# Attention scores of one batch on 64-row array tiles, operands buffered by half batch

### What does this kernel compute?

```python
q = (layernorm(x) @ wq.T) ; k = (ctx @ wk.T) ; v = (ctx @ wv.T)      # 16 heads of 8
attn = softmax(einsum('bhnd,bhmd->bhnm', q, k) * 8 ** -0.5)
x = x + (einsum('bhnm,bhmd->bhnd', attn, v) merged) @ wo.T + bo
r = layernorm(x)                                                     # then per row one expert:
e = argmax(r @ centroids.T)
x = x + r + relu(layernorm(r) * g[e] + b[e] @ W1[e] + b1[e]) @ W2[e] + b2[e]
```

### What was edited?

The 16 heads are divided by quads between the upper and the lower 64 array rows (8 rows for each dimension: six products and two of zeros). A score matmul now covers one head on 64 rows, with 100 columns, so a batch has 192 of them where it had 96 of 200 columns, and each still has a weight load of 128 columns of its own. In a unit the matmuls of the first two blocks alternate between the two row tiles and go to different banks; the third block's four go to one row tile alone. `ks` and `qs` hold half a batch's key tiles each, and both are written once per half: 24 operand DMAs in a batch where there were 18 (each of the `qs` DMAs now takes both sides). Values (`va`) and context (`ctx_s`) are kept once, not twice; the context is loaded in three chunks, and a batch's last values are computed at its own start. The key chunks are 512, 512 and 420 columns. The jobs beside the units and VectorE's order of them change (V2, K0, K1, V0, O, K2, T, V1, Q, R0, R1, R2; keys one batch ahead, not two), each `take_values` also waits until the old values were used and signals through one more small memset, and the score bound is taken in the last batch. TensorE's loop body is one batch.

```diff
-KCH = [(0, 482), (482, 482), (964, 480)]
+KCH = [(0, 512), (512, 512), (1024, 420)]
 KC = len(KCH)
 VCH = 4
+FREED_BY = (5, 10, 15)
+V_READY, VCOPIES = (1, 2, 4), 4
 HP = H // 2
 VW = 2 * HD + 1
 UNITS = 16
 UB = 3
 TERMS = [(0, 0), (0, 1), (0, 2), (1, 0), (1, 1), (2, 0)]
 SIDES = 2
-DR = len(TERMS)
-ROWS = SIDES * HD * DR
-RT = ROWS // SIDES
+RT = P // SIDES
+DR = RT // HD
+HJ = H // SIDES
+HT = KT // 2
+HALF = HT * P
+HALVES = [(0, HALF), (HALF, M - HALF)]
...
 def side_of(h):
-    return h % SIDES, h // SIDES
+    return h // 4 % SIDES, h // 8 * 4 + h % 4
...
-JOBS = ["V0", "V1", "V2", "K0", "K1", "K2", "O", "T", "Q", "R0", "R1", "R2"]
-PREPARE = ["K0", "K1", "K2", "T", "Q"]
-SLOT = {"V0": 0, "V1": 1, "V2": 2, "B0": 3, "B1": 5, "K0": 3, "K1": 5, "K2": 7, "O": 8.5, "T": 10, "Q": 11,
-        "R0": 12.5, "R1": 13.5, "R2": 14.5}
-FIRST_SLOT = {"K0a": 0, "K1a": 2, "K2a": 3.5, "Ta": 5, "Qa": 6, "V0": 7, "V1": 8, "V2": 9, "K0": 10, "K1": 12, "K2": 13.5,
-              "T": 14.5, "Q": 15}
-EARLY_BANK = {"K0": 0, "K1": 1, "K2": 2, "V0": 3, "V1": 4, "V2": 5}
+JOBS = ["V2", "K0", "K1", "V0", "O", "K2", "T", "V1", "Q", "R0", "R1", "R2"]
+SLOT = {"V2": 0, "K0": 1, "K1": 3, "V0": 5, "O": 7, "K2": 9, "T": 10, "V1": 11, "Q": 12, "R0": 13, "R1": 14, "R2": 15,
+        "B0": 1, "B1": 3}
...
-        ks = [cut([ROWS, HP, MPAD], BF16) for _ in range(2)]
-        qs = [cut([ROWS, HP, 2 * N], BF16) for _ in range(2)]
+        ks = [cut([P, HJ, HALF], BF16) for _ in range(2)]
+        qs = [cut([P, HJ, N], BF16) for _ in range(2)]
         kparts = [cut([D, 3, M], BF16) for _ in range(2)]
         qparts = [cut([D, 3, N], BF16) for _ in range(2)]
         krest = [cut([D, KCH[0][1]]) for _ in range(KC)]
-        ctx_s = [cut([D, M]) for _ in range(2)]
-        va = [cut([P, KT, HP, VW]) for _ in range(2)]
+        ctx_s = cut([D, M])
+        va = cut([P, KT, HP, VW])
         probs = [cut([P, UB, 4 * N]) for _ in range(PSLOTS)]
...
+            def operands(kb, par, h):
+                m0, mn = HALVES[h]
                 for r, (part, _) in enumerate(TERMS):
-                    sp.dma_start(ks[par][r:ROWS:DR, :, 0:M], kparts[par][:, part, :]).then_inc(ks_loaded[par], 16)
+                    sp.dma_start(ks[h][r:P:DR, :, 0:mn], kparts[par][:, part, m0:m0 + mn]).then_inc(ks_loaded[h], 16)
                 sp.wait_ge(q_split, kb + 1)
                 for r, (_, part) in enumerate(TERMS):
-                    for side in range(SIDES):
-                        sp.dma_start(qs[par][side * RT + r:(side + 1) * RT:DR, :, side * N:(side + 1) * N],
-                                     qparts[par][side * HD * HP:(side + 1) * HD * HP, part, :]).then_inc(qs_loaded[par], 16)
-            operands(0, 0, False)
-            context(2, 0, job(0, "V2", "before") + 1)
+                    sp.dma_start(qs[h][r:P:DR, :, :], qparts[par][:, part, :]).then_inc(qs_loaded[h], 16)
+            def batch(b, other, kind):
+                sp.wait_ge(aux_ps, job(b, "V2", kind) + 1)
+                context(b + 1, 2)
+                sp.wait_ge(k_split, b * KC + (KC + 2))
+                for side in range(SIDES):
+                    sp.wait_ge(sc_ps[side], b * UNITS + (2 * UNITS + UNITS // 2))
+                operands(b + 1, other, 0)
+                if kind != "late":
+                    sp.wait_ge(aux_ps, job(b, "V0", kind) + 1)
+                    context(b + 2, 0)
+                    sp.wait_ge(aux_ps, job(b, "V1", kind) + 1)
+                    context(b + 2, 1)
+                sp.wait_ge(k_split, b * KC + 2 * KC)
+                for side in range(SIDES):
+                    sp.wait_ge(sc_ps[side], (b + 3) * UNITS)
+                operands(b + 1, other, 1)
...
@@ -486,7 +508,8 @@
             def exponentials(b):
                 for u in range(UNITS):
-                    act.wait_ge(sc_ps, b * UNITS + (u + 1 + 2 * UNITS))
+                    for side in range(SIDES):
+                        act.wait_ge(sc_ps[side], b * UNITS + (u + 1 + 2 * UNITS))
                     act.wait_ge(pv_done, b * UNITS + u + 1)
...
+            def take_values(kb, j, n, bank=AUX_BANK):
                 t0 = j * VCH
                 whole = VCH if j < KT // VCH - 1 else VCH - 1
                 dve.wait_ge(aux_ps, n + 1)
+                if not isinstance(kb, int) or kb:
+                    dve.wait_ge(pv_done, kb * UNITS + (PSLOTS - UNITS + FREED_BY[j] + 1))
                 ins = nc.vector.tensor_copy(
-                    va[par][:, t0:t0 + whole, :, 0:VW - 1],
-                    ps[:, bank, 0:whole * D].rearrange("m (t p d) -> m t p d", t=whole, p=HP))
-                if whole == VCH:
-                    ins.then_inc(aux_free, 1)
-                else:
-                    ins.then_inc(v_part, 1)
-                    nc.vector.tensor_copy(va[par][0:LAST, KT - 1, :, 0:VW - 1],
+                    va[:, t0:t0 + whole, :, 0:VW - 1],
+                    ps[:, bank, 0:whole * D].rearrange("m (t p d) -> m t p d", t=whole, p=HP)).then_inc(v_done, 1)
+                if whole < VCH:
+                    dve.wait_ge(v_done, kb * VCOPIES + V_READY[j] - 1)
+                    nc.vector.tensor_copy(va[0:LAST, KT - 1, :, 0:VW - 1],
                                           ps[0:LAST, bank, whole * D:VCH * D].rearrange("m (p d) -> m p d", p=HP))\
-                        .then_inc(aux_free, 1)
+                        .then_inc(v_done, 1)
+                dve.wait_ge(v_done, kb * VCOPIES + V_READY[j])
+                nc.vector.memset(credit[0:1, 8:9], 0.0).then_inc(aux_free, 1)
...
+            def score(bank, t, quad, c):
+                side, j = side_of(4 * quad + c)
+                rows = slice(side * RT, (side + 1) * RT)
+                return nc.tensor.matmul(ps[:, bank, c * N:(c + 1) * N], ks[t // HT][rows, j, t % HT * P:(t % HT + 1) * P],
+                                        qs[t // HT][rows, j, :], start=True, stop=True)
+            def scores(b, u, fresh):
+                if u % (UNITS // 2) == 0:
+                    h = u // (UNITS // 2)
+                    pe.wait_ge(ks_loaded[h], b * (len(TERMS) * 16) + len(TERMS) * 16)
+                    pe.wait_ge(qs_loaded[h], b * (len(TERMS) * 16) + len(TERMS) * 16)
                 if not fresh:
                     pe.wait_ge(exp_done, b * UNITS + u - 1)
-                for k in range(UB):
-                    t, quad = divmod(UB * u + k, 4)
-                    for i in range(2):
-                        p = 2 * quad + i
-                        last = nc.tensor.matmul(ps[:, UB * (u % 2) + k, i * 2 * N:(i + 1) * 2 * N],
-                                                ks[par][:, p, t * P:(t + 1) * P], qs[par][:, p, :],
-                                                start=True, stop=True)
-                last.then_inc(sc_ps, 1)
-            def weigh(b, par, u, alone):
+                r = UB * (u % 2)
+                t0, q0 = divmod(UB * u, 4)
+                t1, q1 = divmod(UB * u + 1, 4)
+                t2, q2 = divmod(UB * u + 2, 4)
+                for c in range(4):
+                    score(r, t0, q0, c)
+                    ins = score(r + 1, t1, q1, c)
+                ins.then_inc(sc_ps[q1 % SIDES], 1)
+                for c in range(4):
+                    ins = score(r + 2, t2, q2, c)
+                ins.then_inc(sc_ps[q2 % SIDES], 1)
...
-            batch(0, 0, 0, "first")
-            with pe.Fori(0, B // 2 - 2) as i:
-                batch(i * 2 + 1, i, 1, "middle")
-                batch(i * 2 + 2, i + 1, 0, "middle")
-            batch(B - 3, B // 2 - 2, 1, "middle")
-            batch(B - 2, B // 2 - 1, 0, "late")
-            batch(B - 1, B // 2 - 1, 1, "last")
+                scores(0, u, True)
+            batch(0, "first")
+            with pe.Fori(1, B - 2) as b:
+                batch(b, "middle")
+            batch(B - 2, "late")
+            batch(B - 1, "last")
```

More of the change, by code:

```diff
@@ L61, in by_side @@
         side, j = side_of(h)
-        new[:, side * HD * HP + j:(side + 1) * HD * HP:HP] = wT[:, h * HD:(h + 1) * HD]
+        new[:, side * RT + j:(side + 1) * RT:HJ] = wT[:, h * HD:(h + 1) * HD]
     return new
@@ L282, in _ @@
         def _(pool):
[L284 to L290, removed]
+            nc.gpsimd.memset(va[:, 0:KT - 1, :, VW - 1:VW], 1.0).then_inc(pads_done, 1)
+            nc.gpsimd.memset(va[:, KT - 1, :, :], 0.0).then_inc(zeroed, 1)
+            pool.wait_ge(zeroed, 1)
+            nc.gpsimd.memset(va[0:LAST, KT - 1, :, VW - 1:VW], 1.0).then_inc(pads_done, 1)
+            nc.gpsimd.memset(ks[1].rearrange("r j m -> r (j m)").bitcast(F32), 0.0).then_inc(pads_done, 1)
             pool.wait_ge(consts_ready, 4)
@@ L343, in finish_rows, with batch @@
                 store_rows(b, b, par, before)
-            prepare(0, 0)
+            def batch(b, other, rows_before, queries):
+                last_part(b + 1, other, 0)
+                last_part(b + 1, other, 1)
+                if queries:
+                    query_norm(b + 2)
+                if rows_before is not None:
```

(149 more changed lines are left out.)

137 lines of the change are left out of this document (52 added, 85 removed).

### Where does the old version spend its time?

How to read it: one execution, slowest core, us unless ns; L and a number is a source line. 1 busy time by engine, 2 the same in 40 slices (tenths; PEclk the granted TensorE clock), 3 DMA queues, 4 the chain that set the end, 5 groups by cost and what they waited for, 6 DMA issues and landing times.

```text
span 1033.9 us, 31254 instructions
## 1 busy us (share of the span) xinstructions
PE 915.6 (89%) x11171; PEld 652.3 (63%) x11172; DVE 668.6 (65%) x1794; ACT 609.7 (59%) x642; POOL 278.5 (27%) x462
## 2 busy tenths in 40 slices
PE   3799999999999999999999999999999999954993
PEld 2466666666666666666666666666666666634883
DVE  5367777777777777777777777777777777442331
ACT  0456666666666666666666666666666666731551
POOL 2112222222222222222222222222222222121664
PEclk8799999999999999999999999999999999975997
DMA  6577444445555554455444444555555444223771
GB/s 174 128 177 224 113 109 110 110 106 121 124 124 124 124 124 106 114 123 118 112 108 111 109 108 110 124 124 124 124 124 121 110 114 97 69 66 105 218 203 39
DMA packets 81105, 126.01 MB, mean 122 GB/s; under 512 B 35170, under 2 KB 46637, under 8 KB 80940
## 3 DMA queue, kind: packets, MB, share of 16 engines
q1 hardware_dynamic: 76204, 117.27, 47.6%
q0 software_dynamic: 3136, 5.08, 1.8%
q10 hardware_dynamic: 1728, 3.18, 1.1%
HBM read 41.37 MB, written 8.68 MB: 48 GB/s over the span
## 4 chain that ended last, share of the span: by engine, by line
PE 39%; DVE 36%; issue 11%; POOL 7%; SPq 4%; DVEq 2%; DMA 2%; POOLq 0%; ACT 0%; ACTq 0%
PE ps L1066 14%; PE ps L1047 8%; PE ps L1004 6%; DVE arena L613 6%; DVE arena L608 6%; PE ps L985 4%; DVE arena L656 4%; POOL out_x L381 3%; DVE arena L652 3%; DVE arena L662 2%; PE ps L1013 2%; DVE arena L651 2%; DVE kmax L617 2%; POOL r_rstd L315 2%; SPq L423 1%
## 5 line engine op out<-in xcount | busy, mean ns | idle before, releaser
L493 ACT ACTIVATE arena<-ps 128x1200 f32<-128x1200 f32 x512 | 571.8, 1169 | 338.1 <-PE ps L1047 337.9
L1047 PE MATMUL ps<-arena 96*128 96x200 bf16 x3072 | 309.9, 251 | 11.3 <-DMA arena<-arena 10.6
L1047 PEld LDWEIGHTS ps<-arena 96*128 96x128 bf16 x3072 | 265.2, 99 | 84.6 <-issue 63.7
L1066 PE MATMUL ps<-arena 128*17 128x200 f32 x6144 | 316.0, 338 | 0.0
L301 POOL TENSOR_TENSOR arena<-arena 128x482 bf16<-128x482 f32 (+1 forms) x96 | 105.9, 1103 | 419.4 <-DVE arena L616 419.4
L1066 PEld LDWEIGHTS ps<-arena 128*17 128x17 f32 x6144 | 155.3, 97 | 92.0 <-issue 21.6
L985 PE MATMUL ps<-arena,wk_s 128*128 128x482 f32 (+1 forms) x192 | 104.9, 631 | 13.8 <-DVE arena L613 7.6
L624 DVE COPY arena<-ps 128x512 f32<-128x512 f32 (+1 forms) x96 | 62.3, 649 | 78.4 <-PE ps L1004 74.9
L1004 PE MATMUL ps<-wv_s,arena 128*128 128x128 f32 (+1 forms) x768 | 111.0, 285 | 0.0
L1004 PEld LDWEIGHTS ps<-wv_s,arena 128*128 128x128 f32 (+1 forms) x768 | 91.8, 187 | 14.7 <-DVE arena L624 10.4
L608 DVE CAST arena<-ps 128x482 bf16<-128x482 f32 (+1 forms) x96 | 63.2, 659 | 35.9 <-PE ps L985 21.2
(11 more groups left out here) (108 smaller groups left out, 691.8 us busy)
## 6 DMA issues: line engine op xcount, KB each, us to landing
arena<-arena SPq DMA_DIRECT2D x192, 361.0 KB, 6.8
arena<-in_ctxT SPq DMA_DIRECT2D x32, 722.0 KB, 4.1
arena<-arena SPq DMA_DIRECT2D x384, 12.5 KB
arena<-in_pack SPq DMA_DIRECT2D x20, 259.0 KB, 2.7
arena<-y_dram SPq DMA_DIRECT2D x32, 128.5 KB, 2.8
arena<-in_pack ACTq DMA_DIRECT2D x12, 259.0 KB, 3.4
y_dram<-pad_s SPq DMA_DIRECT2D x8, 385.5 KB, 5.0
w_s<-in_w SPq DMA_DIRECT2D x1, 2048.0 KB, 8.4
```

The costliest lines, as they stand in the source:

```text
L493: nc.scalar.activation(probs[u % PSLOTS], ps[:, r:r + UB, 0:4 * N], ACT.Exp, scale=SCALE)\
L1047: last = nc.tensor.matmul(ps[:, UB * (u % 2) + k, i * 2 * N:(i + 1) * 2 * N], ks[par][:, p, t * P:(t + 1) * P], qs[par][:, p, :], start=Tr ...
L1066: last = nc.tensor.matmul(ps[q:q + VW, O_BANK, c:c + 2 * N], va[par][:, t, p, :], probs[u % PSLOTS][:, k, i * 2 * N:(i + 1) * 2 * N], star ...
```

### How fast was the old version?

| what | before |
|---|---|
| median of three runs | 1035.54 us (1035.34 to 1036.17) |
| profiled execution, its own time | 1035.79 us |
| span of the profile | 1033.9 us |
| TensorE matmuls busy | 915.6 us (89%), 11171 instructions |
| TensorE weight loads busy | 652.3 us (63%) |
| VectorE busy | 668.6 us (65%) |
| ScalarE busy | 609.7 us (59%) |
| GpSimd busy | 278.5 us (27%) |
| DMA, mean | 122 GB/s, 81105 packets |
| chain that ended last | PE 39%, DVE 36%, issue 11%, POOL 7%, SPq 4% |

### What happened to the run time?

Slower: a run takes 11.1% more time than it did.

The changed kernel takes 1150.11 us (median; 1146.99 to 1152.96) where the kernel before takes 1035.44 us: a ratio of 1.1105, 95% interval 1.1076 to 1.1135, slower. The span of the profile is 1148.4 us where it was 1033.9. Between the first output job (88.1 us into the span, before 87.1) and the last (1039.4, before 925.1) lie 951.3 us where 838.0 lay, so 113 of the 115 us are lost in the batch loop: a batch takes 31.3 us in the median, where it took 27.6.

A forecast was written before the change was run, and what follows sets the result against it. TensorE was taken to set the pace, with VectorE's ordered work close behind. From 1035.5 us, 56 in the batch loop (1.8 a batch over 31) and 4 at the start came off, giving 975 us, 80% range 935 to 1045.

The forecast's parts named there:

- TensorE sets the pace, with VectorE close behind.: Batch loop before: TensorE busy 94.85 of 100 us and pacing it, VectorE's ordered work close behind at 72.79.
- The saving on the scores, 2.4 us a batch.: Score matmuls: two units fall from 1.14 us to 0.80 to 0.88, about 0.3 us saved eight times a batch.
- the floor of half of 95 ns: Score matmuls: one turn, a concurrent pair or a single matmul, cannot take less than half of the old 95 ns.
- 0.6 us of new waits.: Batch loop: half-operand DMAs and VectorE's more rigid order give back 0.6 us, leaving 1.8 us less per batch.
- The SP queue as a limit.: SP queue: issuing key, query and context DMAs takes 20.8 to 23.6 us per batch; halves wait for old halves' scoring.
- The start, 4 us less.: Kernel start: only one half is needed, 10 to 11 us of DMA issue instead of 14.2, about 4 us less.
- The strongest way to slower: weight loads that do not overlap.: Score matmuls: the two tiles' weight loads do not overlap, 1.32 us per two units, about 1077 us; slower overall 0.24.

### Why was the prediction wrong?

The forecast was 975 us, faster, from 56 us saved in the batch loop and 4 us at the start. The kernel became 115 us slower.

**The main cause.** TensorE now waits for VectorE, which works off its jobs in a fixed order. The faster scores bring TensorE sooner to the job that multiplies the attention output with its weights, and the new order puts that job at unit 7 of 16, behind four other jobs, where it stood at unit 8, behind six. VectorE has its operand ready only some 13 us after the first of these jobs, so TensorE stands still for about 2.6 us there in nearly every batch (82.4 us in all), and its granted clock then falls from 1.00 to 0.50, in most batches for some 3 us and in six for some 6. Two runs show it. Only exchanging that job with the third key job took the changed kernel from 1150.1 to 1086.0 us, and the wait ahead of the output jobs from 82.4 to 21.8. Only leaving out a maximum over the keys on VectorE, which no matmul waits for, took it to 1082.5; there the wait at the output job fell by 10.0 us only, the idle time at the values' jobs by 33.3, and matmuls were busy 24.7 us less as the clock fell less often. So VectorE's work, in its fixed order, holds TensorE in several places, and the output job is the largest of them.

**"TensorE sets the pace, with VectorE close behind."** That was right for the kernel before (94.85 of 100 us busy), and was not followed to its end. An engine that leads by so little gives up its lead when its work shrinks. With the 64-row tiles put into the old kernel alone, and TensorE's loop written out, its matmuls were busy 71 us less and the kernel only about 12 us faster (1025.0 beside 1037.5): the rest became waits, the largest of them for VectorE. The Trainium skill says as much in "TensorEngine Tiling (Array Packing)", section "PSUM Bottleneck": tiling makes the matmuls faster, not the emptying of their results. The run agrees: VectorE, which empties the bank, was busy 673.8 us there and 668.6 before.

**The saving on the scores, 2.4 us a batch.** It came, and larger: 24 short matmuls take 0.73 us, not 0.80 to 0.88, and the score matmuls were busy 104.7 us less over the run (309.9 to 205.2), where 77 were forecast. The mechanism, pairs of row tiles at work at once, was right for half of it. Of the gain of 0.41 us per two units the alternation between the row tiles brings 0.2: with neighbours mostly on the same tile the 24 took 0.93 us (one run), 39 ns each, still less than the 1.14 before and below the floor of half of 95 ns that the prediction set for one turn. Where that other half comes from, the runs do not show.

**"0.6 us of new waits."** This is the step that failed: the prediction gave VectorE's stricter order 0.6 us a batch, and the clock nothing. TensorE's idle time grew by 136.8 us, 4.3 us a batch. On top of it the halved clock made the same instructions longer: beside the old kernel with the tiles and its loop written out, whose same 14243 matmuls were busy 844.4 us, those of the changed kernel were busy 48.9 us more (the weighing 335.1 instead of 316.1, the key jobs 114.6 instead of 105.1, the scores 205.2 instead of 196.7, the output jobs 28.5 instead of 22.3). The estimate had no list of what VectorE must do ahead of each job. In the changed kernel VectorE has 11.8 us of work from the end of the first of the four jobs up to the output job (values 0.85, shuffle 0.6, two key splits 5.0, two picks 2.55, values 0.75, reciprocal 1.4, two small steps 0.65). TensorE has about 10.4 us between the same two points (four weighings of 1.21, three times two units of scores at 0.73, and three jobs of 1.1 to 1.2). The trace before had the durations of these VectorE steps, but for one of 0.06 us, and they add up to some 11.0 us there (an estimate: the picks were 1.0 us shorter in all, the multiplication ahead of the output 0.6 longer). Set beside TensorE's 10.4, that would have shown VectorE as the later of the two, if not by how much.

**"The SP queue as a limit."** The prediction had this queue issue DMAs for 20.8 to 23.6 us of each batch. It did not become a limit: the 24 operand DMAs take 15.2 us to issue, since each took 0.63 us, where the prediction reckoned with 0.71 to 0.94 and more, and the score matmuls waited for a DMA once only, at the start (11.4 us).

**"The start, 4 us less."** The first scores began at 35.0 us instead of 31.8, and the first output job at 88.1 instead of 87.1: no gain, and a loss of about 1 us; the rest of the loss lies in the batch loop, where a batch took 31.3 us and 27.6 before.

**"The strongest way to slower: weight loads that do not overlap."** It did not happen: 24 scores took 0.73 us, not the 1.32 of that case. The slower side came from an engine that this sentence did not name.

**Why the change has one batch per loop body.** The old kernel with the tiles alone, two batches in the body, took 1154.0 us for another reason: TensorE stood still for 7.3 us at the jump back, 95.6 us in all, and ran at half clock behind it. With that loop written out, and nothing else changed, it took 1025.0. So twice the score instructions in a body of two batches is too much to jump back in, and the single-batch body avoids it: the changed kernel shows no such standstill (TensorE's idle time with no cause in the profile is 1.0 us in all), and its instruction queue moved 19 packets where the looped one moved 143. The written-out one moved 114, without a standstill. The Trainium skill, "Runtime: NRT & Kernel Launch", section "Instruction fetch mechanics", says that a taken branch out of the window of code at hand must wait for a fetch; the run agrees, with the 7.3 us. By that page TensorE's store holds 2048 instructions; a body has about 2 x 856 matmuls and weight loads here and 2 x 664 before, waits not counted, which does not place the limit exactly. Why one standstill lasts 7.3 us stays open: during the one that ended at 451.6 us the 16 DMA engines were busy nearly all the time (shares of 0.95 to 1.14 from 444 to 451), and whether the fetch waited behind other DMAs was not tried.

**What stays open.** From the changed kernel (1150) to the old order with the tiles, loop written out (1025), there are 125 us. The exchange of two jobs gives 64 of them, and the key maximum besides it 24 more (1062.4 us), though the kernel with the old order still takes that maximum. Of the last 37 us some 8 lie ahead of the first output job (94.9 us into the span, beside 87.0) and the rest in the batches (27.6 us in the mean, beside 26.7). How they divide among the single values buffer, the half-batch operands and the order was not tried one by one.

### What carries over to other kernels?

Before making the leading engine faster, list what the next engine must finish ahead of each point where the leader needs it; the leader's gain ends at the first of these that comes late. Here a wait of 2.6 us on TensorE cost 1 to 3 us more in clock in most batches (30.6 to 32.7 us a batch beside 29.6 where the clock stayed up), so place a job whose operand is late behind other work: that brought 64 us here, though other waits grew. When the instructions of a loop body grow much, look at TensorE's idle time behind the jump back, and write the loop out in one run to see what the jump costs.

### What did the runs show of the hardware?

Not every wait brought the clock down. In the changed kernel it stayed at 1.00 after two of 28 waits of 2.6 us for the output's operand; without the maximum over the keys these waits were 2.3 us, and it stayed up after 13 of 28 (batches of 28.1 to 28.4 us, beside 29.0 to 30.3). With the two jobs exchanged and no maximum the values' job at 438.33 us starts after a wait of 1.30 us and takes its usual 1.16 us; with the jobs exchanged alone one after the same wait took 2.08:

```profile
417.86 2.08 PE L1036 MATMUL ps<-wv_s,arena 128*128 128x128 f32 x8 [1.30 <-DVE xnT L604]
```

What decides it, the runs do not show.

VectorE's pick (`tensor_scalar`, 128 x 200) takes 817 ns in the mean after the change and took 321 before. After, it starts while GpSimd runs its part of the key split:

```profile
423.76 1.16 POOL L303 TENSOR_TENSOR arena<-arena 128x512 bf16<-128x512 f32 x1 [3.80 <-DVE arena L642]
```

This step runs from 423.76 to 424.92, and the pick at 424.19 ends at 425.05. Before, the picks at 406.86 and 407.67 took 0.32 and 0.33 us with GpSimd idle. The multiplication ahead of the output went the other way, 884 ns before and 366 after: it was beside GpSimd's step before, and is not now. The Trainium skill, "SBUF — State Buffer", section "SBUF: two separate sides", calls this a pair of ports that the two engines lock for a whole instruction; the times agree, as this pick ends 0.1 us after GpSimd's step does. No run here took GpSimd's step away, but one moved it: without the maximum over the keys it fell beside the next VectorE instruction (`scalar_tensor_tensor`), which then took 1155 ns in the mean instead of 427, and the pick took 320 again. So the slow instruction is the one that runs beside GpSimd's step, whichever it is of these.
